# A feed-forward, attention, feed-forward layer on eight cores: residual loads in pairs, and four changes of order

## What was changed

In the first block, the factor of tile 0 and its normalized copy stand ahead of the statistics of tile 1, and tile 1 is loaded in two halves with a semaphore each in place of as one. The residuals of phase one come two units in a transfer (512 KB) into one of two slots, where one unit (256 KB) came into one of four; the next pair is asked for when both units of a slot have been used. Between the last units and `KT` of block 7 stand four parts of `Q` in place of two, and one more part stands ahead of `KM0`. The parts of `Q` for tiles 5, 6 and 7 are spread over the attention steps of tiles 0, 1 and 2 as one list, where each tile's steps had eight parts of their own.

```diff
@@ first_tiles
-    return (b1[0:2] + r1[0:1] + b1[2:3] + rn[0:1] + xn[0:2] + b1[3:4] + r1[1:2]
-            + xp[0:1] + rn[1:2] + xn[2:4] + b1[4:6] + r1[2:3] + xp[1:2]
+    return (b1[0:2] + r1[0:1] + rn[0:1] + xn[0:2] + b1[2:4] + r1[1:2] + xp[0:1]
+            + rn[1:2] + xn[2:4] + b1[4:6] + r1[2:3] + xp[1:2]
@@ phase2_order
-    o += [('FZ', 7, 0, 0), ('XH', 7, 0, 0)] + q[2][4:] + q[3][:2]
-    o += [('KT', 7, 0, 0), ('XH', 7, 1, 0), ('KM0', 0, 0, 0)] + q[3][2:4]
+    o += [('FZ', 7, 0, 0), ('XH', 7, 0, 0)] + q[2][4:] + q[3][:4]
+    o += [('KT', 7, 0, 0), ('XH', 7, 1, 0)] + q[3][4:5] + [('KM0', 0, 0, 0)]
     o += [(st, 0, 0, 0) for st in ('QS', 'QX', 'QN', 'QR')]
-    o += q[3][4:6] + [('KM1', 0, 0, 0)] + q[3][6:]
+    o += q[3][5:7] + [('KM1', 0, 0, 0)] + q[3][7:]
...
-    for j in range(3):
-        o += spread([j], q_parts(5 + j), at)
+    o += spread([0, 1, 2], q_parts(5) + q_parts(6) + q_parts(7), at)
@@ RINGS
-RINGS = {'xsl': 3, 'xsp': 5, 'x1p': 4, 'xal': 4, 'fsl': 5, 'fos': 4, 'w1l': 16,
+RINGS = {'xsl': 3, 'xsp': 6, 'x1p': 4, 'xal': 2, 'fsl': 5, 'fos': 4, 'w1l': 16,
@@ tiles
-        xa = [sb(f'xa{i}', 512, F32) for i in range(4)]
+        xab = sb('xab', 2048, F32)
...
+        xa = [xab[:, 512 * i:512 * i + 512] for i in range(4)]
@@ piece (the first tiles)
             if n < 6:
-                return xs0[n], R['xsp'][n if n < 2 else n // 2 + 1], 16
+                return xs0[n], R['xsp'][n if n < 4 else 4], 16
             if n < 8:
-                return xs[n - 6], R['xsp'][4], 16
+                return xs[n - 6], R['xsp'][5], 16
@@ VectorE, U
-                            v.wait_ge(R['xal'][i % 4], 16 * (i // 4 + 1))
+                            v.wait_ge(R['xal'][i // 2 % 2], 16 * (i // 4 + 1))
@@ GpSimd, ahead of the weight loads
-            g.wait_ge(R['xsp'][3], 16)
+            g.wait_ge(R['xsp'][4], 16)
@@ SyncE, load_xa
-                                         512 * (b % 4) + 512]
-                y.dma_start(out=xa[i % 4][:, :], in_=src).then_inc(
-                    R['xal'][i % 4], 16)
+                                         512 * (b % 4) + 1024]
+                h = i // 2 % 2
+                y.dma_start(out=xab[:, 1024 * h:1024 * h + 1024],
+                            in_=src).then_inc(R['xal'][h], 16)
@@ SyncE, the first tiles
-            for t, buf in ((1, xh[1][:, 4096:8192].bitcast(F32)),
-                           (2, x1buf[:, :]), (3, xsb[:, 0:2048])):
+            for n in range(2, 4):
+                load_xs(n)
+            for t, buf in ((2, x1buf[:, :]), (3, xsb[:, 0:2048])):
                 y.dma_start(out=buf, in_=xt[t]).then_inc(
-                    R['xsp'][t + 1], 16)
+                    R['xsp'][t + 2], 16)
@@ SyncE, the first residuals, then after each unit
-                    for i in range(4):
+                    for i in (0, 2):
                         load_xa(i)
...
-                    if key in N_XA and N_XA[key] + 3 < len(XA_LIST):
-                        load_xa(N_XA[key] + 3)
+                    if (key in N_XA and b % 2 == 1
+                            and N_XA[key] + 2 < len(XA_LIST)):
+                        load_xa(N_XA[key] + 2)
```

## The computation

```python
# x: (2, 4096, 2048) f32
x = x + 0.5 * ffn(layernorm(x))     # phase one, for all tokens of the sequence
x = x + attn(layernorm(x))          # phase two: latent attention, 16 heads
x = x + 0.5 * ffn(layernorm(x))

def ffn(x):                         # K = 8 experts of rank R = 64
    h = relu(x @ W1 + b1)
    alpha = softmax(h @ W2 + b2)
    vx = einsum('krd,bsd->bskr', V, x)
    uvx = einsum('kdr,bskr->bskd', U, vx)
    return einsum('bsk,bskd->bsd', alpha, uvx)
```

## Baseline

| | |
|---|---|
| time, median of 3 | 1322.14 us (1321.8 to 1322.91) |
| profiled execution | 1322.86 us, span of its slowest core 1321.2 us |
| spans of the eight cores | 1313.1 to 1321.2 us |
| TensorE (PE) busy | 1271.4 us, 96% |
| VectorE (DVE) busy | 592.2 us, 45% |
| ScalarE (ACT) busy | 536.4 us, 41% |
| chain that ended last | PE 90%, DMA 4%, issue 2% |
| DMA | 210.32 MB, mean 159 GB/s |
| granted TensorE clock | 0.998 to 1.000 |

### Profiler output for the unedited kernel

One profiled execution on the slowest core, in us unless ns is written; L12 is line 12 of the kernel. 1 busy time (PEld: TensorE's weight loads), 2 busy tenths in 40 slices (PEclk: granted clock), 3 DMA queues, 4 the chain that ended last, 5 costly groups with the idle time before them and its releaser, 6 DMA issues.

```text
span 1321.2 us, 28098 instructions; the slowest of 8 cores (1313.1 to 1321.2 us)
## 1 busy us (share of the span) xinstructions
PE 1271.4 (96%) x9541; PEld 678.8 (51%) x9707; DVE 592.2 (45%) x1135; ACT 536.4 (41%) x1003; POOL 94.7 (7%) x147
## 2 busy tenths in 40 slices
PE   3999999999999989999999999999999999999998
PEld 2655545455454444454454454565565555555544
DVE  4400574644636526526625438745643241225304
ACT  4521133231322322323221201588788888885110
POOL 5000000000000000000000000311001010000000
PEclk9999999999999999999999999999999999999999
DMA  8999775995995986977959846124552112126763
GB/s 201 222 170 175 176 176 135 200 214 112 226 248 126 230 196 139 246 166 161 251 126 242 206 93 159 49 82 145 140 165 66 49 67 89 72 63 196 255 207 128
DMA packets 154647, 210.32 MB, mean 159 GB/s; under 512 B 90000, under 2 KB 100496, under 8 KB 149776
## 3 DMA queue, kind: packets, MB, share of 16 engines
q1 hardware_dynamic: 138672, 163.39, 47.1%
q0 software_dynamic: 15840, 45.13, 19.8%
HBM read 174.44 MB, written 46.14 MB: 167 GB/s over the span
## 4 chain that ended last, share of the span: by engine, by line
PE 90%; DMA 4%; issue 2%; DVE 1%; ACT 1%; SPq 1%; POOL 0%; DVEq 0%; ACTq 0%; POOLq 0%
PE ps_w L788 30%; PE ps_m L947 9%; PE ps_m L888 7%; PE ps_w L1079 7%; PE ps_m L838 6%; PE ps_m L1037 4%; PE ps_m L1139 4%; PE ps_m L1079 3%; PE ps_x L1112 3%; PE ps_kv L1112 3%; PE ps_kv L893 2%; PE ps_m L899 2%; DMA x2n_d<-xn 2%; PE ps_w L838 2%; DMA vw<-xt 1%
## 5 line engine op out<-in xcount | busy, mean ns | idle before, releaser
L788 PE MATMUL ps_w<-xh,w1s 128*128 128x512 bf16 x1934 | 442.2, 380 | 3.6 <-issue 1.4
L788 PEld LDWEIGHTS ps_w<-xh,w1s 128*128 128x128 bf16 x1984 | 188.9, 98 | 222.6 <-issue 9.4
L1528 ACT ACTIVATE hb<-ps_w,cf_sb 128x512 bf16<-128x512 f32 x126 | 86.1, 683 | 406.5 <-PE ps_w L788 294.1
L1079 PE MATMUL ps_w<-w1s,kt_sb 65*128 65x512 bf16 x384 | 141.7, 380 | 4.3 <-ACT vupt_sb L1599 1.6
L947 PE MATMUL ps_m<-uw,sT 128*128 128x512 bf16 x557 | 139.3, 379 | 1.7
L888 PE MATMUL ps_m<-vw,xh 128*128 128x512 bf16 x463 | 130.1, 382 | 3.3 <-DVE sp L1227 3.3
L1599 ACT ACTIVATE vupt_sb<-ps_w 128x512 bf16<-128x512 f32 x179 | 104.3, 600 | 24.5 <-PE ps_x L1112 12.2
L1263 DVE SCALAR_TENSOR_TENSOR xa<-ps_m,sg,xa 128x512 f32<-128x512 f32 x96 | 71.5, 745 | 91.4 <-PE ps_m L947 85.6
L1599 ACT ACTIVATE q2l_sb<-ps_w 128x512 bf16<-128x512 f32 x179 | 103.9, 600 | 17.9 <-PE ps_x L1112 8.8
L893 PE MATMUL ps_kv<-wkv_sb,xh 128*128 128x128 bf16 x480 | 105.5, 220 | 1.1 <-issue 0.2
L947 PEld LDWEIGHTS ps_m<-uw,sT 128*128 128x128 bf16 x588 | 54.6, 98 | 56.2
(11 more groups left out here) (199 smaller groups left out, 1522.9 us busy)
## 6 DMA issues: line engine op xcount, KB each, us to landing
xa<-xt SPq DMA_DIRECT2D x126, 256.0 KB, 7.0
xsb<-xt SPq DMA_DIRECT2D x48, 512.0 KB, 7.4
w1s<-w_d SPq DMA_DIRECT2D x32, 512.0 KB, 3.6
x_d<-x1buf SPq DMA_DIRECT2D x12, 1024.0 KB, 7.0
w1s<-w POOLq DMA_DIRECT2D x16, 512.0 KB, 38.5
mix<-wq POOLq DMA_DIRECT2D x32, 256.0 KB, 9.5
w_d<-w1s SPq DMA_DIRECT2D x16, 512.0 KB, 9.1
mix<-wop POOLq DMA_DIRECT2D x32, 256.0 KB, 7.5
```

The lines of the kernel that those rows point to most:

```text
L788: mm = t.matmul(pw[:, :], w1s[:, 2048 * b + 128 * k:2048 * b + 128 * k + 128], xh[a % 2][:, 512 * k:512 * k + 512], start=(k == 0), stop=( ...
L1079: mm = t.matmul(pw[:, :], kt_sb[:, 128 * i:128 * i + 128], qat[j % 2][:, 512 * hg:512 * hg + 512], start=True, stop=not extra)
L1528: s.activation(hb_of(a, b)[:, :], pw[:, :], AF.Relu, bias=b1[:, b:b + 1]).then_inc(S['relu'], 1)
```

## Timing with the edit

The kernel now needs 0.59% more time.

The kernel became slower: 1332.91 us (median of 9 runs, lowest 1326.84) against 1322.91 us; the ratio is 1.0059, with a 95% interval of 1.0036 to 1.0082. A few runs were disturbed and stand in the medians but not in the ratio. The forecast was 1321.5 us (1317 to 1327). The profiled execution has spans of 1318.2 to 1335.1 us by core, where before they were 1313.1 to 1321.2 us.

What follows compares the result with a forecast made beforehand. The prediction took TensorE to bound the kernel, 1271 of 1321 us busy. Its terms, -0.2 - 2.4 - 0.5 + 2.0 + 0.5 = -0.6 us, gave 1321.5 us, range 1317.0 to 1327.0.

Steps and rivals of the forecast that it cites:

- lateness in phase one: Blocks before the last stretch: pairs have about 9.5 us against median landings of 8.3 or 7.9; 0.5 us of stall allowed.
- The prediction's other side: Loaded blocks: landings of 15 us and more outrun lead and banks, 6 us in all, 1328 us; slower had chance 0.26.
- The turn to phase two: Turn: added query parts cover most of TensorE's 1.16 and 1.23 us waits for the last statistics chain, up to 2.4 us won.
- 2.0 us given back by late pairs: Last stretch before the last statistics: VectorE slips by 2 to 3 us, giving back about 2 us of the gain.
- The joined spread of query parts: Query parts spread over three attention tiles, where TensorE is already over 94% busy: 0.5 us won.
- The start: First block: tile 0 normalized about 3 us sooner, head start ending in the wait at block 1's transposes; gain 0 to 0.4 us.

## Afterwards

### Why the prediction was wrong

**The main cause.** The forecast was 1321.5 us (1317 to 1327), which is no change; the kernel took 1332.91 us, 0.59% longer (interval 0.36 to 0.82%). The residual loads in pairs are the cause: put alone into the kernel before they made it 0.73% slower (0.48 to 0.98%), and the change without them was level (ratio 0.9996, 0.9984 to 1.0008). What hurts is that a load is issued later, when both units of a slot have been used: single loads of the old size, issued at that moment, made the kernel 0.52% slower (0.27 to 0.77%). These intervals overlap, so a small part of the transfer's size isn't excluded. In the two traces the slowest core took 1335.1 us in place of 1321.2, and phase one (the first feed-forward, up to the first query product) alone took 744.9 us there in place of 729.6.

**The step that failed: lateness in phase one.** The prediction gave each pair a lead of 9.5 us (from its issue until VectorE comes to its unit) against a median landing of 8.3 us, let three PSUM banks hide the rest, and allowed 0.5 us of stall. Two things were wrong in it. First, the lead is uneven. VectorE takes the units 1.4 to 6.2 us apart, and SyncE, which issues in order, sent one late pair behind a transposing transfer whose issue took 3.50 us. Over all eight cores, between 400 and 715 us, the median lead of a pair was 11.8 us, but it was under 8.8 us for 72 of 219 pairs, and for 6 of 447 single loads before. Of the 30 pairs that VectorE waited for there, 26 had a lead under 9.5 us, 6.8 in the median, and they landed in 6.4 to 13.6 us. The landings as a whole were no slower (median 7.2 us, before 7.3), but they scatter: a single load took up to 19.3 us before, on the core whose median was read. VectorE's summed wait for residuals rose from a median of 3.6 us a core to 19.3 us (another kernel with the old loads had 9.3 us). Second, the banks protect only the unit itself, and not always: in phase one TensorE waited 2.8 us for the bank of a late unit on another core. VectorE runs in order, so the statistics and normalized copies behind the late unit come late, the transfers that follow them bunch up in SyncE's queue, a store is issued late, ScalarE waits for its buffer ahead of the gate's exponential, and TensorE stops at the product with V, on the slowest core for 5.01 us some 40 us after the late residual, twice. Over all eight cores these stops came to 17.9 us, where before they were 7.3. Behind them the core ran for a while at a lower granted clock (0.68 and 0.83 in the mean of 10 us, so part of the time at 1.2 GHz in place of 2.4), with products of 0.63 us in place of 0.38. That core's phase one of 744.9 us compares with 724.5 on a core without a stop. The prediction's other side (landings of 15 us and more that outrun lead and banks, 1328 us) had the place right, but these 30 late pairs landed in less than 15 us, and neither this chain nor the clock was in it.

The Trainium skill, "DMA: Bandwidth & Descriptors", section "Rules for kernel authors", says to issue a DMA early and to wait on its semaphore late, so that its fixed setup cost overlaps with computing. The runs agree that the moment of issue matters: it alone cost 0.52%. The Trainium skill, "TensorE: Matmul & The Clock Gate", section "HAM oscillation — how this bites in real kernels", says that waits for DMA between groups of products let the clock drop, so that the next group starts slow. The trace agrees, with 0.63 us a product behind the idle time of 5.01 us.

**The turn to phase two: right on the gain, short on the loss.** The turn is the stretch from the first query product to the first attention step. The forecast was 2.4 us won by more query products ahead of the two statistics waits, 2.0 us given back by late pairs. Without the pairs the turn took 52.8 us in place of 54.8, 2.0 us won. With pairs and the new order it took 55.9 us in the median, so the pairs give back 3.1 us there; on the old order they cost 3.5 us (58.3 against 54.8). VectorE was forecast to slip by 2 to 3 us ahead of the last statistics; its waits for residuals there came to 2.8 to 5.1 us a core.

**The joined spread of query parts: wrong sign.** It was given 0.5 us of gain, from filling short idle times. It ends the last query product closer to the first output product, and the loads of the output weights may start only then, since they overwrite the query weights. In the changed kernel every core waited 1.1 to 2.3 us for them, where before it was 0.5 us at most, and after the longer of these waits the clock fell. On the core with a wait of 2.26 us:

```profile
895.00:900.00 5.00, 2.74 (x25) 1.50 (x22) 0.72 (x2) 1.49 (x4) 0.00 (x0) 0.90 1.03 348
900.00:905.00 5.00, 5.00 (x31) 2.47 (x30) 4.69 (x8) 2.33 (x4) 0.00 (x0) 0.50 0.70 267
905.00:910.00 5.00, 5.00 (x46) 2.65 (x44) 3.58 (x7) 4.14 (x10) 3.62 (x4) 0.92 0.02 3
```

The granted clock (the column after the five engines) is 0.50, which is 1.2 GHz, for five microseconds: 31 products where the next stretch has 46. From the first output product to the last attention step the cores took 310.1 to 314.3 us in place of 308.8 to 309.5. The spread alone, on the kernel before, gave a ratio of 1.0014 (0.9997 to 1.003), which is not clear of no effect, so its part in the total is small. That the late weights and not the spread make the loss in this stretch is shown: with single loads and the list of query parts used up 8 attention steps earlier the wait was gone and the stretch took 308.9 us. That kernel took 1319.13 us, ratio 0.998 (0.997 to 0.9989) to the kernel before.

**The start: half right.** The factor ahead of the next statistics did bring the first normalized copy forward, on one late core from 14.92 to 12.47 us, and the head start was lost at the transposes of block 1, as forecast. But the step was forecast as 0 to 0.4 us won, with the landings of block 1 as they were. In every trace four cores come early and four late. Over the three kernels with this part the early ones have the first product with W1 over half of block 1 at 45.0 to 46.8 us and the late ones at 49.6 to 52.2 us; over the four without it, 45.5 to 46.9 and 47.9 to 50.2 us. In the medians the early cores won 0.6 us and the late ones lost 2.4 us. The late cores lose because the first tile of block 1 lands later there: at 36.9 to 38.3 us (median 37.3) with this part, at 34.8 to 37.6 us (median 35.6) without it, and its load is issued some 0.9 us later; on the early cores the medians are 32.5 and 32.0 us. TensorE's longest wait at the transposes of block 1 was 2.0 to 3.7 us on all twelve late cores with this part, and at most 0.9 us on those without it, but for one: there the tile landed at 37.6 us, and the wait was 2.2 us. The part was never run alone; the other parts act later, so the comparison of these traces isolates it up to that point. Why the load lands later on the late cores only, and whether the wider distance between cores has to do with phase one being free of stops on nearly all cores of the kernels that have this part and single loads, stays open.

### What to carry to other kernels

Joining two loads in the same buffer space halves the number of slots and delays the next issue until both halves are used: compare the shortest leads, where the issuing queue is busy, with the slow landings of the busiest stretch, and not an average lead with a median landing, before counting any gain. A bank or a slot hides at most the lateness of its own stream; follow what stands behind the waiting instruction in each in-order engine and in the queue that issues the transfers. When filling work is moved later in a stage, look for loads that wait for its end.

### What was not expected of the hardware

A wait of TensorE of about 2 us costs more than itself: with waits of 2.1 to 2.3 us for the output weights, in the kernels with the joined spread, the stretch from the first output product to the last attention step, which holds the wait, grew by 3.7 to 5.4 us over its usual 308.9 us, while with 1.0 to 1.1 us it grew by 0.9 to 1.5 us. The clock did not fall on every core alike: with a wait of 1.5 us one core was at 0.66 in the five microseconds behind it, with 1.6 us another stayed at 1.00.

In all seven traces, of each two neighbouring cores (0 and 1, 2 and 3, and so on) one comes early and the other late at the start: their first half product stands at 45.0 to 46.9 us and at 47.9 to 52.2 us. Which of the two is late changes from trace to trace.
